# Style layers and softplus spread over the first stage of a four-layer conditioned transformer

## The diff under test

- On TensorE up(2) moves ahead of the setup products, and the four style products leave the end of L0: style_layer(0) to (3) stand in the first two groups, one behind turn_x1, one behind keys_queries.
- turn_x1 writes one PSUM bank (0) for every group instead of alternating between two, as the style products use the other; it waits for the modulate of the group before.
- On ScalarE the three mask scalings move ahead of the setup evictions. The style evictions become style_step(0) to (3), in the first two groups; the fourth ends with Abs. Exp moves to the third group, Ln to the fourth, behind modulate, and the load of the Exp table behind the fourth group's keys and queries.
- On VectorE add_input(2) moves ahead of adaptive().

```diff
         down(3)
+        up(2)
 
         pe.wait_ge(early_loaded, EARLY)
...
-        up(2)
         adapt(3)
-        pe.wait_ge(setup_a, 2)
-        mm(ps[:, 1, 112:128], w_h1[:, :], hyp[0:SE, 0, :]).then_inc(setup_pe, 1)
-        pe.wait_ge(setup_a, 3)
-        mm(ps[:, 1, 128:144], w_h2[:, :], hyp[:, 1, :]).then_inc(setup_pe, 1)
         up(3)
-        pe.wait_ge(setup_a, 4)
-        mm(ps[0:64, 1, 144:160], w_s1[:, :], hyp[:, 2, :]).then_inc(setup_pe, 1)
-        pe.wait_ge(setup_a, 5)
-        mm(ps[:, 1, 160:176], w_s2[:, 0:128], hyp[0:64, 3, :])
-        mm(ps[:, 1, 176:192], w_s2[:, 128:256], hyp[0:64, 3, :]).then_inc(setup_pe, 1)
-        pe.wait_ge(setup_a, 6)
         pe.wait_ge(setup_v, SETUP_ADA)
...
+        def style_layer(k):
+            pe.wait_ge(setup_a, 2 + k)
+            if k == 0:
+                ins = mm(ps[:, 1, 112:128], w_h1[:, :], hyp[0:SE, 0, :])
...
+            ins.then_inc(setup_pe, 1)
 
         def turn_x1(g):
             pe.wait_ge(xn1_ready, g + 1)
-            if g >= 2:
-                pe.wait_ge(yT_ready, g - 1)
-            for j in range(GB):
-                ins = pe.transpose(bank4(g % 2)[:, j, :], xn1[:, g * GB + j, :], ident[:, :])
+            if g:
+                pe.wait_ge(yT_ready, g)
+            for j in range(GB):
+                ins = pe.transpose(bank4(0)[:, j, :], xn1[:, g * GB + j, :], ident[:, :])
             ins.then_inc(yT_psum, 1)
...
         for g in range(NG - 1):
             turn_x1(g)
+            if g < 2:
+                style_layer(2 * g)
             keys_queries(g)
+            if g < 2:
+                style_layer(2 * g + 1)
             values_rows(g)
...
+        pe.wait_ge(setup_a, 6)
         pe.wait_ge(qkf_ready, 2 * (NG - 1))
         scores(0)
...
         down_gelu(3)
+        early_masks()
         act.wait_ge(setup_pe, 2)
...
-        def soft_plus():
-            act.wait_ge(l_act, 2)
-            act.activation(sty[:, 3, :], sty[:, 2, :], ACT.Abs).then_inc(l_act, 1)
...
+        def style_step(k):
+            act.wait_ge(setup_pe, 4 + k)
...
+            if k == 3:
+                affine(sty[:, 2, :], ps[:, 1, 160:176], 1.0, col(C_SG)).then_inc(l_act, 1)
+                affine(sty[:, 1, :], ps[:, 1, 176:192], 1.0, col(C_SB)).then_inc(setup_a, 1)
+                act.wait_ge(l_act, 2)
+                act.activation(sty[:, 3, :], sty[:, 2, :], ACT.Abs).then_inc(l_act, 1)
+
+        def plus_exp():
             act.wait_ge(l_act, 3)
             act.activation(sty[:, 3, :], sty[:, 3, :], ACT.Exp, scale=-1.0).then_inc(l_act, 1)
+
+        def plus_log():
             act.wait_ge(l_act, 4)
             act.activation(sty[:, 3, :], sty[:, 3, :], ACT.Ln, bias=1.0).then_inc(l_act, 1)
-            act.preload_act_table(ACT.Exp)
...
         for g in range(NG):
             modulate(g)
+            if g < 2:
+                style_step(2 * g)
+            if g == 2:
+                plus_exp()
+            if g == 3:
+                plus_log()
...
+            if g < 2:
+                style_step(2 * g + 1)
+            if g == 3:
+                act.preload_act_table(ACT.Exp)
             act.wait_ge(vy_psum, g + 1)
...
-            if g == 0:
-                soft_plus()
...
         norm_l0(0)
+        add_input(2)
         adaptive()
-        add_input(2)
         norm_l1(0)
```

More of the change, by code:

```diff
@@ L495, in _ @@
         ins.then_inc(setup_pe, 1)
-        up(2)
         adapt(3)
-        pe.wait_ge(setup_a, 2)
-        mm(ps[:, 1, 112:128], w_h1[:, :], hyp[0:SE, 0, :]).then_inc(setup_pe, 1)
-        pe.wait_ge(setup_a, 3)
-        mm(ps[:, 1, 128:144], w_h2[:, :], hyp[:, 1, :]).then_inc(setup_pe, 1)
         up(3)
-        pe.wait_ge(setup_a, 4)
-        mm(ps[0:64, 1, 144:160], w_s1[:, :], hyp[:, 2, :]).then_inc(setup_pe, 1)
-        pe.wait_ge(setup_a, 5)
-        mm(ps[:, 1, 160:176], w_s2[:, 0:128], hyp[0:64, 3, :])
-        mm(ps[:, 1, 176:192], w_s2[:, 128:256], hyp[0:64, 3, :]).then_inc(setup_pe, 1)
-        pe.wait_ge(setup_a, 6)
         pe.wait_ge(setup_v, SETUP_ADA)
         pe.wait_ge(weights_loaded, WEIGHTS)
+        def style_layer(k):
+            pe.wait_ge(setup_a, 2 + k)
+            if k == 0:
+                ins = mm(ps[:, 1, 112:128], w_h1[:, :], hyp[0:SE, 0, :])
+            if k == 1:
+                ins = mm(ps[:, 1, 128:144], w_h2[:, :], hyp[:, 1, :])
+            if k == 2:
+                ins = mm(ps[0:64, 1, 144:160], w_s1[:, :], hyp[:, 2, :])
+            if k == 3:
+                mm(ps[:, 1, 160:176], w_s2[:, 0:128], hyp[0:64, 3, :])
+                ins = mm(ps[:, 1, 176:192], w_s2[:, 128:256], hyp[0:64, 3, :])
+            ins.then_inc(setup_pe, 1)
         def turn_x1(g):
             pe.wait_ge(xn1_ready, g + 1)
-            if g >= 2:
-                pe.wait_ge(yT_ready, g - 1)
+            if g:
+                pe.wait_ge(yT_ready, g)
             for j in range(GB):
-                ins = pe.transpose(bank4(g % 2)[:, j, :], xn1[:, g * GB + j, :], ident[:, :])
+                ins = pe.transpose(bank4(0)[:, j, :], xn1[:, g * GB + j, :], ident[:, :])
             ins.then_inc(yT_psum, 1)
@@ L883, in adapted, with scale_mask, early_masks @@
             act.activation(eT[0:A0, g * GT:(g + 1) * GT], ps[0:A0, 4 + g % 2, :], ACT.Copy).then_inc(eT_ready, 1)
+        def scale_mask(t, j):
+            act.activation(mneg[j][:, :], mask[:, t, :], ACT.Copy,
+                           scale=MASKED).then_inc(mneg_ready, 1)
+        def early_masks():
+            act.wait_ge(mask_loaded, 16)
+            scale_mask(0, 0)
+            scale_mask(1, 1)
+            scale_mask(2, 2)
         down_gelu(0)
@@ L894, in _ @@
         adapted(3)
[L895 to L903, removed]
-        def soft_plus():
-            act.wait_ge(l_act, 2)
-            act.activation(sty[:, 3, :], sty[:, 2, :], ACT.Abs).then_inc(l_act, 1)
+        def style_step(k):
+            act.wait_ge(setup_pe, 4 + k)
+            if k == 0:
+                act.activation(hyp[:, 1, :], ps[:, 1, 112:128], ACT.Relu, bias=col(C_HB1)).then_inc(setup_a, 1)
+            if k == 1:
+                affine(hyp[:, 2, :], ps[:, 1, 128:144], 1.0, col(C_HB2)).then_inc(setup_a, 1)
+            if k == 2:
+                act.activation(hyp[0:64, 3, :], ps[0:64, 1, 144:160], ACT.Relu, bias=col(C_SB1, 64)).then_inc(setup_a, 1)
+            if k == 3:
+                affine(sty[:, 2, :], ps[:, 1, 160:176], 1.0, col(C_SG)).then_inc(l_act, 1)
[3 more added lines that the diff above has]
+        def plus_exp():
             act.wait_ge(l_act, 3)
             act.activation(sty[:, 3, :], sty[:, 3, :], ACT.Exp, scale=-1.0).then_inc(l_act, 1)
+        def plus_log():
             act.wait_ge(l_act, 4)
             act.activation(sty[:, 3, :], sty[:, 3, :], ACT.Ln, bias=1.0).then_inc(l_act, 1)
-            act.preload_act_table(ACT.Exp)
[L914 to L922, removed]
         def modulate(g):
@@ L930, in modulate @@
                 b = g * GB + j
-                ins = affine(yT[g % 2][:, j, :], bank4(g % 2)[:, j, :], ada[:, 0, b:b + 1], ada[:, 1, b:b + 1])
+                ins = affine(yT[g % 2][:, j, :], bank4(0)[:, j, :], ada[:, 0, b:b + 1], ada[:, 1, b:b + 1])
             ins.then_inc(yT_ready, 1)
```

## The program it belongs to

```python
# L0
hidden = gelu(einsum('bsd,ad->bsa', hidden_states, down_W) + down_b)
expert_out = einsum('bsa,boa->bso', hidden, expert_W[idx]) + expert_b[idx][:, None, :]
hidden = expert_out + domain_emb[idx][:, None, :]
x = einsum('bsa,da->bsd', hidden, up_W) + up_b + hidden_states
x = layernorm(x)
# L1, its beginning
emb = silu(_sin_emb(timestep)) @ W_ada + b_ada
scale, shift = split(emb[:, None, :], 2, axis=-1)
x = _ln(x) * (1.0 + scale) + shift          # then q, k, v, attention, ...
# L3, the style
se = subj_emb[subject_ids]
hyp = relu(se @ hyp_w1 + hyp_b1) @ hyp_w2 + hyp_b2
sty = relu(hyp @ sty_w1 + sty_b1) @ sty_w2 + sty_b2
gamma, beta = split(sty, 2, axis=-1)
gamma = softplus(gamma) + 1e-08
h = h_norm * gamma[:, None, :] + beta[:, None, :]   # used in L3 only
```

## Where the time went without the edit

| what | before |
|---|---|
| median of 3 runs | 434.53 us (429.47 to 434.55) |
| the profiled execution | 436.96 us, its span 434.6 us |
| TensorE busy | 335.2 us (77%) |
| VectorE busy | 225.1 us (52%) |
| ScalarE busy | 206.3 us (47%) |
| GpSimd busy | 191.6 us (44%) |
| first keys and queries product starts | 39.77 us |
| first score product of the attention ends | 74.01 us |
| granted TensorE clock, mean | 0.893 |

### Profiler output for the unedited kernel

The page is one execution under the profiler, slowest core; times in us unless marked ns, Lnnn a source line. Parts: engine busy times, 40 slices in busy tenths (PEclk is TensorE's granted clock), DMA queues, the critical chain, the costliest instruction groups (busy, mean ns, idle before and its releaser), DMA issues.

```text
span 434.6 us, 9524 instructions
## 1 busy us (share of the span) xinstructions
PE 335.2 (77%) x2838; PEld 267.8 (62%) x2838; DVE 225.1 (52%) x1343; ACT 206.3 (47%) x558; POOL 191.6 (44%) x209
## 2 busy tenths in 40 slices
PE   3997387799989989988994989348889809868840
PEld 3564243366657666655991789247789809867840
DVE  5579542777988988813055445982423401111504
ACT  1323743255545455463655756146766505545620
POOL 7022520188887888102102247304346773433430
PEclk9855888899999999999997989759999958999995
DMA  7999900052434484080009601365466426786805
GB/s 256 380 417 411 403 14 2 1 194 108 188 122 171 173 346 140 2 265 2 2 2 304 227 21 53 102 181 167 130 192 181 125 62 200 211 245 199 221 28 145
DMA packets 34365, 71.62 MB, mean 165 GB/s; under 512 B 4235, under 2 KB 20747, under 8 KB 32012
## 3 DMA queue, kind: packets, MB, share of 16 engines
q1 hardware_dynamic: 31820, 65.89, 45.5%
q0 software_dynamic: 2496, 5.13, 3.4%
HBM read 55.59 MB, written 15.42 MB: 163 GB/s over the span
## 4 chain that ended last, share of the span: by engine, by line
PE 37%; DVE 30%; issue 10%; SPq 8%; ACT 7%; DMA 5%; POOL 3%; DVEq 0%; POOLq 0%; ACTq 0%
PE ps L441 33%; DVE biasx L1293 9%; DVE bias L1293 3%; DVE st L1341 2%; DMA k_late<-x_rows 2%; SPq L392 2%; SPq L390 2%; SPq L391 2%; SPq L400 2%; ACT yT L867 1%; ACT v_late L1105 1%; ACT late L867 1%; POOL x_rows L1692 1%; POOL y_home L1713 1%; DVE y_rows L1369 1%
## 5 line engine op out<-in xcount | busy, mean ns | idle before, releaser
L1713 POOL DMA_INDIRECT y_home<-k_late,target x46 | 45.0, 978 | 78.1 <-DVE target L1557 56.1
L1105 ACT ACTIVATE v_late<-ps,k_late 128x128 f32<-128x128 f32 x184 | 52.7, 373 | 23.0 <-PE ps L441 23.0
L1642 POOL TENSOR_TENSOR biasx<-biasx,mneg 128x512 f32<-128x512 f32 x40 | 45.1, 1161 | 30.9 <-ACT mneg L916 30.7
L441 PE MATMUL ps<-q_late,k_late 128*128 128x128 f32 x368 | 51.7, 286 | 5.4 <-ACT q_late L1098 5.4
L1561 DVE TENSOR_TENSOR k_late<-ps,k_late 128x128 f32<-128x128 f32 x46 | 13.4, 291 | 81.9 <-PE ps L441 81.7
L441 PE MATMUL ps<-w_area,v_late 128*128 x368 | 51.0, 283 | 5.7 <-ACT v_late L1105 5.7
L968 ACT ACTIVATE p_area<-ps 128x512 f32<-128x512 f32 x64 | 38.2, 598 | 28.3 <-PE ps L441 27.3
L1293 DVE CUSTOM_DVE_ANT_0 biasx<-ps,biasx 128x128 f32<-128x128 f32 x192 | 42.2, 285 | 18.0 <-PE ps L441 17.5
L441 PEld LDWEIGHTS ps<-q_late,k_late 128*128 128x128 f32 x368 | 47.6, 202 | 5.7 <-ACT q_late L1098 5.7
L441 PEld LDWEIGHTS ps<-w_area,v_late 128*128 128x128 f32 x368 | 46.3, 197 | 7.0 <-issue 6.9
L814 PE MATMUL ps<-packed,k_late 128*128 128x128 f32 x46 | 14.0, 305 | 30.2 <-DMA k_late<-x_rows 30.2
(11 more groups left out here) (230 smaller groups left out, 708.8 us busy)
## 6 DMA issues: line engine op xcount, KB each, us to landing
k_late<-in_exp_pack SPq DMA_DIRECT2D x46, 322.0 KB, 3.1
biasx<-in_attn_bias SPq DMA_DIRECT2D x12, 1024.0 KB, 4.9
x_rows<-tail SPq DMA_DIRECT2D x12, 752.5 KB, 20.7
bias<-in_attn_bias SPq DMA_DIRECT2D x4, 1024.0 KB, 11.8
b_late<-in_l_w SPq DMA_DIRECT2D x8, 512.0 KB, 4.6
biasx<-in_l_w SPq DMA_DIRECT2D x8, 512.0 KB, 7.2
k_late<-x_rows SPq DMA_DIRECT2D x46, 64.5 KB, 2.8
w_area<-in_exp_w SPq DMA_DIRECT2D x1, 2048.0 KB, 10.2
```

Of the source, the lines that this page charges most:

```text
L441: return pe.matmul(o, l, r, start=start, stop=stop, **kw)
L1105: ins = act.activation(hid[t % 2][:, c, :], bank4(t % 2)[:, c, :], ACT.Relu, bias=packs[t % NW][:, FF + c:FF + c + 1])
L1642: ins = pool.tensor_tensor(part, part, mneg[t % GB][:, :].unsqueeze(1).to_broadcast([S, HQ, S]), ALU.add)
L1713: pool.indirect_dma_start(y_home, bass.IndirectOffsetOnAxis(ap=target[:, t:t + 1], axis=0), y_out[t % NY], None).then_inc(y_sent[t // NT][ ...
```

## A guess before measuring

The attention waits for the last group's keys and queries, so delays ahead of it were taken to reach the kernel's end in full. 2.9 + 4.6 - 0.6 = 6.9 us saved from 434.5 gives 427.6 us, between 423.0 and 431.5.

## Measured

| what | before | after |
|---|---|---|
| median | 434.54 us (4 runs, 429.47 to 435.9) | 425.37 us (4 runs, 417.76 to 428.58) |
| the profiled execution | 436.96 us, span 434.6 | 428.58 us, span 426.3 |
| first turn starts | 36.99 us | 36.89 us |
| first scores end | 74.01 us | 65.01 us |

The medians differ by 9.2 us.

A forecast was written before the change was run, and what follows sets the result against it.

The forecast's parts named there:

- The style layers ahead of the first turn: Ahead of the attention: without the style products and evictions up(3) could start near 32.0 us and end near 34.1, saving 2.9 us.
- Softplus out of TensorE's wait: Between first group's rows and second group's modulate: three table loads and three steps leave TensorE's idle wait, saving 4.6 us.
- Two style layers put back between queries and values: On TensorE between queries and values: two style layers of 0.3 to 0.6 us each cost together about 0.6 us.
- Exp and Ln in ScalarE's waits: 1.5 us each with tables, falling into ScalarE's waits for keys; what sticks out is absorbed by its next wait.
- the way to a slower kernel: Granted clock rising 20 us later within 89 to 200 us would cost 10 us, about 437.6 us; chance of slower 0.04.

## Looking back

### Why the prediction was off

The forecast was 427.6 us, 6.9 us less than before, most likely within 2%. The median, 425.37 us, lies in the range, but the ratio, 0.969 (0.960 to 0.979), is clear of 2%: the saving was under-sized, and what was missing is the clock of TensorE. In what follows the turn of a group is its four transposes ahead of the keys and queries, and the gap is the idle time of TensorE ahead of the second group's keys.

- **The style layers ahead of the first turn, forecast 2.9 us: held.** With short adapt products in both kernels the first turn starts at 36.99 us before and at 33.81 us after, 3.2 us sooner; the last adapt products start at 29.33 and 29.22 us, so nearly all of it lies where the style layers stood, and the other moves of the change ahead of that place had given 0.1 us. With long ones it was 39.98 us (the kernel before with six filler products, which stand behind that turn) and 36.89 us (after), 3.1 us. The one trace of before and the first of after, compared without that, show nothing (36.99 and 36.89 us), because they differ by 3 us in how fast the adapter products ran.
- **Softplus out of TensorE's wait, forecast 4.6 us: held as the length of the wait.** The idle time ahead of the second group's keys fell from 6.71 to 1.92 us; from that group's turn to its keys, where a style product now stands too, it is 2.74 us in place of 7.31, 4.6 us less. The measured 4.58 us hold three table loads of 1.28 us each with their three steps: load, step and next load follow at 47.22, 48.52 and 48.75 us. The Trainium skill, ScalarE: Activation LUTs, section "What ACT_TABLE_LOAD costs", gives 1283 ns for a load and 1380 ns more of drain, 2.66 us for a switch; an estimate from it is 8.0 us for three switches. The trace agrees on the load (1.28 us) and not on the drain, so the measured 4.58 us decides.
- **Two style layers put back between queries and values, forecast 0.6 us: somewhat more.** The products took 0.29 and 0.55 us, but on the path the first group grew by 0.3 us from its keys to its value rows (3.86 us in place of 3.57 or 3.58), and the second by 0.75 us from its keys to the next turn (4.29 us in place of the 3.54 that it takes at the upper level without them): 1.0 us.
- **Exp and Ln in ScalarE's waits, forecast nothing: held.** From the third group's keys to the fourth's it is 6.28 us in either kernel.
- **The step that failed: the products behind the gap were kept at their old durations.** The sum took waits from the path and left everything else as long as it was, and the granted clock came in only as the way to a slower kernel, by a later rise within the attention, where it read 1.00 from 89 to 200 us in both kernels. In fact the long wait for softplus had made the products behind it slow: the granted clock fell from 1.00 to 0.50 between 51 and 53 us of the kernel before, inside the gap, and keys, queries and value rows of the second group took 6.2 us from start to the next turn before, and 4.3 us after, one style layer included. With ScalarE's softplus left whole and six more products put into the gap, that stretch was 3.54 us. With softplus alone spread it was 3.54 us too, and order and clock together saved 7.8 us from the first turn to the end of the first scores, 0.6 us of it ahead of the gap. With softplus in one piece a group later, the gap (6.61 us) and the long durations (3.78 us) moved to that group and the kernel took 432.8 us, against 425.03 for the kernel after.

So the main cause of the measured outcome is that TensorE no longer stands idle for 6.7 us in the first stage: 4.6 us of it is the wait itself and 2.65 us the clock that fell in it (6.19 us against 3.54 for the second group's products up to the next turn); the style layers ahead of the first turn give 3.2 us more, and 1.0 us is paid back for the two that stand between the products. That is about 9.4 us. Two traces of the kernels before and after that both begin their first product at 6.9 us and have short adapt products end their first scores at 74.01 and 64.66 us, 9.35 us apart; the medians differ by 9.2 us in one comparison and by 12.4 (437.4 and 425.03) in another.

The Trainium skill, TensorE: Matmul & The Clock Gate, section "What's actually happening", says that "the default state is throttled, and activity releases the throttle". The traces agree behind the gap: keys and queries took 3.78 us behind 6.6 to 6.7 us of idle time in all three traces that had such a gap, and 1.98 or 1.99 us for the second group behind 1.6 to 2.1 us in the other traces but one (with four filler products, 2.81 us behind 3.28). Ahead of the first turn they do not come out so simply: in the kernel before the granted clock fell from 1.00 to 0.50 between 17 and 18 us, though TensorE was busy for 12.00 of 12.00 us from 12 to 24 us, and stayed at 0.50 with TensorE busy for 10.00 of 10.00 us from 20 to 30 us.

What stays open: the lowest times (417.76 us after, 424.33 with six fillers, 428.66 before) have no trace, so what the ratio holds beyond these 9.4 us (0.969 stands for 13.3 us) is not explained. The fourth group's keys ran at the lower level in some traces and at the upper in others (3.43 and 3.48 us in the two traces of before, 1.98 with six fillers added, 1.98 and 3.63 us in the two of after), and with four fillers the third group's keys took 3.60 us, behind 2.1 us of idle time each, so the length of the gap is not all that decides.

### What to carry to other kernels

A wait of TensorE costs its length and, where the clock falls in it, also the longer time of the products behind it (here 3.78 us in place of 1.98 for one group's keys and queries); so a sum of waits removed can be too low where the next products ran at the lower level, here by 2.65 us. Look at the durations of equal products before and behind each gap before pricing it. Before two traces are compared, line them up at a point behind the part that varies by itself (here the first turn), or a 3 us difference of one execution hides a 3 us effect of the change.

### What was not expected of the hardware

- TensorE was busy for 10.00 of 10.00 us from 20 to 30 us of the kernel before, with a granted clock of 0.50 in all of them. It had been at the upper level before: the sixteen adapt products at 14.15 us took 1.93 us, and the eight up products behind them 1.16 us. Then the clock fell without any idle time (1.00 from 14 to 17 us, 0.77 in the next, 0.50 from 18 us on; the next eight up products took 2.07 us), and it came back only in the first group's value rows, behind 44 us.
- The same start differs between executions: the first sixteen adapt products took 1.93 to 2.13 us in four of the eight traces and 3.62 us in the other four, which moves the first turn by 3 us. The kernel after has one of each; the kernel before has the short duration in both its traces and the long one in the three with changes behind the first turn.
- The clock column of a window can read 1.00 where durations show the lower level, as from 12 to 37 us in the kernel after. The Trainium skill, TensorE: Matmul & The Clock Gate, section "Seeing it yourself", says that these clock events have been "observed to be unreliable"; this trace agrees. A higher mean clock is then no sign of a faster execution: the first trace of the kernel after has a mean of 0.930 and a span of 426.3 us, the second 0.901 and 422.7 us.
